# Six attention layers on one core: wider probability-value groups, row shifts in two steps, the length check's column as a step of its own, and a new order of steps

### Which function is being tuned?

```python
energy = jnp.einsum('bhsk,bhtk->bhst', Q, K)
lengths = jnp.sum(energy[:, :, 0, :] != 0, axis=-1)
energy = jnp.where(cols[None, None, None, :] >= lengths[:, :, None, None], -jnp.inf, energy)
if causal:                       # attention 2
    energy = jnp.where(cols[None, :] > cols[:, None], -jnp.inf, energy)
score = jax.nn.softmax(energy / jnp.sqrt(jnp.asarray(dk, energy.dtype)), axis=-1)
out = jnp.einsum('bhst,bhtk->bhsk', score, V) * m
```

### What does the change do?

- pvg takes eight heads at once: two groups a unit, each of 16 matmul calls, where there were four of 8. `pt` has five buffers instead of four. (The trace shows each float32 matmul call as two records, so "x16" is a group of 8 calls.) An ACT exponential waits for the group that used its buffer.
- nmt: DVE writes the rounded negated maximum straight from the transposed PSUM tile, and then from PSUM again the remaining part, with its sign turned; row SHIFT_R + 1 of the keys holds -1 instead of 1. POOL issues the first transfer after the first of the two steps. Before, there were three steps with a copy of the negated maximum in SBUF between them.
- DVE's work for the length check (`q0col`, `q0blk`) is a step "q0b" of its own with its own place in the tables. It was done at "e0".
- `mask0`, `mask0_t` and `pen_row` share memory with `on` and `xF`.
- Most places in PRE and POST are changed. The entries of attention 2 are shown; in attention 3 q0b stands at -7 and e0 at -6.3 as before.

```diff
--- before.py
+++ after.py
-PT_SLOTS = 4
+PT_SLOTS = 5
...
-    2: [("xtr", 0, -15.3), ("pq", 0, -14), ("pql", 0, -13.7), ("qin", 0, -9.3), ("pk", 0, -9.3),
-        ("kin", 0, -9.1), ("pkl", 0, -9), ("pen", 0, -8.6), ("e0", 0, -5.8), ("len", 0, -5.5),
-        ("kcp", 0, -3.1), ("qcp", 0, -2.9), ("qcp", 1, -2), ("kcp", 1, -0.25), ("pvv", 0, -0.2)],
...
+    2: [("xtr", 0, -15), ("pq", 0, -14), ("pql", 0, -13.7), ("qin", 0, -9.6), ("pk", 0, -9.3),
+        ("kin", 0, -9.1), ("pkl", 0, -9), ("pen", 0, -8.6), ("q0b", 0, -6.8), ("e0", 0, -5.8),
+        ("qcp", 0, -5.75), ("len", 0, -5.5), ("kcp", 0, -2.5), ("qcp", 1, -2.1), ("kcp", 1, 0.45),
+        ("pvv", 0, 0.5)],
...
         for i in range(2):
             add(8 * n + 4 * i + 4.6, "nmt", n, i)
             add(8 * n + 4 * i + LAG + 4.4, "pvout", n, i)
-        for c in range(QUADS):
-            add(8 * n + 2 * c + LAG + 2, "pvg", n, c, 2)
+            add(8 * n + 4 * i + LAG + 4, "pvg", n, i, 2)
...
-        negm_lo = sb("negm_lo", [16, 2, P])
+        maxm_lo = sb("maxm_lo", [16, 2, P])
...
+        mask0 = on[:, 0, :].bitcast(BF16).rearrange("p (f s) -> p f s", f=2)
+        mask0_t = on[:, 1, :].bitcast(BF16).rearrange("p (f s) -> p f s", f=2)
+        pen_row = xF[0:B, 0, :]
...
                             for row in (SHIFT_R, SHIFT_R + 1):
-                                sp.dma_start(raw_k[row:P:GROUP], t["ones"]).then_inc(rows_in, 16)
+                                sp.dma_start(raw_k[row:P:GROUP], t["ones" if row == SHIFT_R else "minus"]).then_inc(rows_in, 16)
...
                     elif kind == "e0":
 
-                        pe.wait_ge(q0_ready, nth(e))
+                        pe.wait_ge(q0_ready, nth(("q0b", n, 0)))
...
                     elif kind == "pvg":
 
-                        pe.wait_ge(exp_done, nth(("st", n, 2 * i + 1)))
+                        pe.wait_ge(exp_done, nth(("st", n, 4 * i + 3)))
                         if i == 0:
                             if a == 0:
                                 wait_out(pe, ("pvt", n, 0))
                                 wait_out(pe, ("pvt", n, 1))
                             else:
                                 wait_out(pe, ("pvv", n, 0))
-                        if i % 2 == 0:
-                            if count := nth(("pvout", n, i // 2)) - 1:
-                                pe.wait_ge(ote_ready, count)
-                        for kh in range(2):
-                            q0 = kh * P if a == 2 else 0
-                            for j in range(4):
-                                s = 4 * i + j
-                                at_p = (n * PAIRS + s // 2) % PT_SLOTS
-                                last = nc.tensor.matmul(ps_pv[32 * j:32 * j + 32, i % 2, q0:S], vaug[:, rot, kh, s, :],
-                                                        pt[:, at_p, s % 2, kh * S:(kh + 1) * S - q0],
-                                                        start=kh == 0, stop=kh == 1)
+                        if count := nth(("pvout", n, i)) - 1:
+                            pe.wait_ge(ote_ready, count)
+                        for c in range(2):
+                            for kh in range(2):
+                                q0 = kh * P if a == 2 else 0
+                                for j in range(4):
+                                    s = 8 * i + 4 * c + j
+                                    at_p = (n * PAIRS + s // 2) % PT_SLOTS
+                                    last = nc.tensor.matmul(ps_pv[32 * j:32 * j + 32, c, q0:S], vaug[:, rot, kh, s, :],
+                                                            pt[:, at_p, s % 2, kh * S:(kh + 1) * S - q0],
+                                                            start=kh == 0, stop=kh == 1)
...
                         if g >= PT_SLOTS:
                             m, p = divmod(g - PT_SLOTS, PAIRS)
-                            act.wait_ge(pv_done, nth(("pvg", m, p // 2)))
+                            act.wait_ge(pv_done, nth(("pvg", m, p // 4)))
                         used = 3 * P if a == 2 else 2 * S
                         nc.scalar.activation(pt[:, g % PT_SLOTS, :, 0:used], ps_st[:].rearrange("p j a b -> p j (a b)")[:, :, 0:used],
                                              ACT.Exp, scale=SCALE).then_inc(exp_done, 1)
                     elif kind == "pvout":
-                        act.wait_ge(pv_done, nth(("pvg", n, 2 * i + 1)))
+                        act.wait_ge(pv_done, nth(("pvg", n, i)))
 
                         wait_filled(act, ("otr", n - 1, i))
                         nc.scalar.activation(ote[:, i], ps_pv[:], ACT.Copy).then_inc(ote_ready, 1)
...
-                    elif kind == "e0":
+                    elif kind == "q0b":
                         wait_out(dve, ("pq", n, 0))
 
                         wait_filled(dve, ("e0", n - 1, 0))
...
 
                         if n > 0:
                             dve.wait_ge(*shifted(n - 1, i))
-                        out_of_bank(e, nc.vector.tensor_scalar(negm_t[:, i, :], bank[0:16, 0:P], FLOOR, -1.0, ALU.max, ALU.mult))
-                        if a > 0:
-                            wait_out(dve, e)
-                            link(nc.vector.tensor_copy(negm_hi[:, i, :], negm_t[:, i, :]))
-                            nc.vector.tensor_tensor(negm_lo[:, i, :], negm_t[:, i, :], negm_hi[:, i, :].bitcast(F32),
-                                                    ALU.subtract).then_inc(negm_split, 1)
+                        if a == 0:
+                            out_of_bank(e, nc.vector.tensor_scalar(negm_t[:, i, :], bank[0:16, 0:P], FLOOR, -1.0, ALU.max, ALU.mult))
+                        else:
+                            nc.vector.tensor_scalar(negm_hi[:, i, :], bank[0:16, 0:P], FLOOR, -1.0,
+                                                    ALU.max, ALU.mult).then_inc(negm_made, 1)
+                            dve.wait_ge(negm_made, nth(e, lambda m, j: attention(m) > 0))
+                            out_of_bank(e, nc.vector.scalar_tensor_tensor(maxm_lo[:, i, :], bank[0:16, 0:P], FLOOR,
+                                                                          negm_hi[:, i, :].bitcast(F32), op0=ALU.max, op1=ALU.add))
...
                     if kind == "nmt" and a > 0:
-                        pool.wait_ge(negm_split, nth(e, lambda m, j: attention(m) > 0))
+                        pool.wait_ge(negm_made, nth(e, lambda m, j: attention(m) > 0))
                         nc.gpsimd.dma_start(q_st[SHIFT_R:P:GROUP, rot, 4 * i:4 * i + 4, :], negm_hi[:, i, :].bitcast(F32)).then_inc(split_in[rot][i], 16)
-                        nc.gpsimd.dma_start(q_st[SHIFT_R + 1:P:GROUP, rot, 4 * i:4 * i + 4, :], negm_lo[:, i, :]).then_inc(split_in[rot][i], 16)
+                        wait_out(pool, e)
+                        nc.gpsimd.dma_start(q_st[SHIFT_R + 1:P:GROUP, rot, 4 * i:4 * i + 4, :], maxm_lo[:, i, :]).then_inc(split_in[rot][i], 16)
                     elif kind == "pb":
...
+        "minus": -np.ones((2, PAIRS, S), np.float32),
```

More of the change, by code:

```diff
@@ L77 @@
[L77 to L80, removed]
-    4: [("xtr", 0, -12.4), ("pq", 0, -11.2), ("pql", 0, -9.8), ("qin", 0, -9.6), ("pk", 0, -9.4),
-        ("pkl", 0, -9), ("kin", 0, -7.65), ("qcp", 0, -6.8), ("kcp", 0, -3.6), ("qcp", 1, -1.6),
-        ("kcp", 1, 0.75), ("pvv", 0, 2)],
@@ L84 @@
[L84 to L87, removed]
+    0: [("ldt", 0, -15.4), ("pq", 0, -9.55), ("pk", 0, -6.8), ("pk", 1, -5.9), ("pen", 0, -5.35),
+        ("pq", 1, -3.65), ("pvv", 0, 0.2), ("pvt", 1, 6.75), ("pvt", 0, 6.9)],
@@ new lines @@
+    1: [("ldt", 0, -17.8), ("xtr", 0, -16), ("qin", 0, -12.6), ("pq", 0, -9.5), ("pql", 0, -9.45),
+        ("kin", 0, -8.45), ("pk", 0, -6.5), ("pkl", 0, -5.25), ("qcp", 0, -1), ("pvv", 0, -0.9),
+        ("kcp", 0, -0.15), ("qcp", 1, 1.2), ("kcp", 1, 1.5)],
+    2: [("xtr", 0, -15), ("pq", 0, -14), ("pql", 0, -13.7), ("qin", 0, -9.6), ("pk", 0, -9.3),
+        ("kin", 0, -9.1), ("pkl", 0, -9), ("pen", 0, -8.6), ("q0b", 0, -6.8), ("e0", 0, -5.8),
+        ("qcp", 0, -5.75), ("len", 0, -5.5), ("kcp", 0, -2.5), ("qcp", 1, -2.1), ("kcp", 1, 0.45),
+        ("pvv", 0, 0.5)],
@@ new lines @@
+    3: [("ldn", 0, -20.3), ("xtr", 0, -14.8), ("ctr", 0, -14.3), ("pq", 0, -10.5), ("qin", 0, -9.95),
+        ("pql", 0, -9.7), ("kin", 0, -9.4), ("pk", 0, -9.15), ("pkl", 0, -8.8), ("pen", 0, -7.2),
+        ("q0b", 0, -7), ("e0", 0, -6.3), ("len", 0, -5.75), ("qcp", 0, -4.1), ("kcp", 0, -3.3),
+        ("qcp", 1, -1.7), ("kcp", 1, 1.1), ("pvv", 0, 1.5)],
+    4: [("xtr", 0, -12.4), ("pq", 0, -11.2), ("pql", 0, -9.8), ("qin", 0, -9.6), ("pk", 0, -9.4),
+        ("pkl", 0, -9), ("kin", 0, -7.35), ("qcp", 0, -6.1), ("kcp", 0, -2.6), ("qcp", 1, -1.6),
+        ("kcp", 1, 0.75), ("pvv", 0, 2.5)],
@@ L88 @@
+    5: [("ldn", 0, -22.7), ("clnA", 0, -17.8), ("clnB", 0, -16.9), ("ctr", 0, -14.3), ("xtr", 0, -10.5),
+        ("pq", 0, -9.8), ("pql", 0, -9.7), ("pk", 0, -9.2), ("pkl", 0, -8.6), ("kin", 0, -6.4),
```

(28 more changed lines are left out.)

### Where does the old version spend its time?

One profiled execution on the slowest core, in us unless ns is written; L12 is line 12 of the kernel. 1 busy time (PEld: TensorE's weight loads), 2 busy tenths in 40 slices (PEclk: granted clock), 3 DMA queues, 4 the chain that ended last, 5 costly groups with the idle time before them and its releaser, 6 DMA issues.

```text
span 2993.1 us, 57648 instructions
## 1 busy us (share of the span) xinstructions
PE 2741.8 (92%) x22720; PEld 1969.4 (66%) x22720; DVE 1894.8 (63%) x3789; ACT 1559.3 (52%) x2129; POOL 757.4 (25%) x838
## 2 busy tenths in 40 slices
PE   7999998999999999888888888888788899999999
PEld 5666665567777777666565555556555567777777
DVE  5666665555555555767667888887565676555542
ACT  1333333555555554545455565556555666666663
POOL 0011111233333322322223444443122222111111
PEclk9999999899999999989899999989888999999999
DMA  2210102443333343544544544434644553453330
GB/s 91 79 40 26 32 23 34 59 75 51 51 51 59 50 56 45 78 51 67 70 67 67 85 66 66 65 54 68 100 55 56 73 76 54 73 69 59 61 52 15
DMA packets 145968, 177.28 MB, mean 59 GB/s; under 512 B 59404, under 2 KB 66204, under 8 KB 145693
## 3 DMA queue, kind: packets, MB, share of 16 engines
q1 hardware_dynamic: 99622, 170.82, 35.9%
q0 software_dynamic: 46080, 2.79, 1.9%
HBM read 39.67 MB, written 4.19 MB: 15 GB/s over the span
## 4 chain that ended last, share of the span: by engine, by line
PE 73%; DVE 12%; DMA 7%; issue 3%; ACT 3%; SPq 1%; POOL 1%; ACTq 0%; DVEq 0%
PE ps_pv L694 10%; PE ps_nat L521 9%; PE ps_misc L753 9%; PE ps_misc L623 8%; PE ps_st L542 7%; PE ps_misc L775 7%; DMA q_st<-negm_lo 6%; PE ps_misc L649 4%; PE ps_misc L726 4%; DVE mx L1022 4%; PE ps_misc L705 3%; PE ps_nat L525 2%; PE ps_st L546 2%; PE ps_misc L743 2%; ACT pt L858 2%
## 5 line engine op out<-in xcount | busy, mean ns | idle before, releaser
L858 ACT ACTIVATE pt<-ps_st 128x1024 f32<-128x1024 f32 (+1 forms) x768 | 758.0, 987 | 680.9 <-PE ps_st L546 326.9
L1022 DVE TENSOR_REDUCE mx<-ps_nat 128x4 f32<-128x1024 f32 x640 | 780.2, 1219 | 472.7 <-PE ps_nat L521 344.5
L542 PE MATMUL ps_st<-q_st,k_st 51*128 51x256 f32 (+1 forms) x2560 | 333.9, 340 | 124.3 <-DMA q_st<-negm_lo 81.0
L694 PE MATMUL ps_pv<-pt,vaug 128*32 128x256 f32 (+1 forms) x6144 | 423.7, 396 | 0.0
L542 PEld LDWEIGHTS ps_st<-q_st,k_st 51*128 51x128 f32 x2560 | 199.8, 193 | 303.2 <-issue 148.9
L521 PE MATMUL ps_nat<-k_st,q_st 49*128 49x256 f32 (+1 forms) x2560 | 283.5, 299 | 54.1 <-DVE mx L1022 29.6
L1157 POOL TENSOR_TENSOR rstd<-var,half_pow 128x2 f32<-128x2 f32 x144 | 103.0, 716 | 832.3 <-DVE var L909 832.2
L1132 POOL DMA_DIRECT2D q_st<-negm_hi x160 | 97.6, 610 | 815.9 <-DVE negm_lo L1033 815.9
L753 PE MATMUL ps_misc<-xF,weights 128*128 128x256 f32 x1152 | 282.9, 389 | 2.0 <-ACT xF L872 1.4
L521 PEld LDWEIGHTS ps_nat<-k_st,q_st 49*128 49x128 f32 x2560 | 209.4, 197 | 81.6 <-DVE mx L1022 25.3
L694 PEld LDWEIGHTS ps_pv<-pt,vaug 128*32 128x32 f32 x6144 | 166.4, 113 | 131.2 <-issue 33.1
(11 more groups left out here) (118 smaller groups left out, 4232.6 us busy)
## 6 DMA issues: line engine op xcount, KB each, us to landing
qk<-upper SPq DMA_DIRECT2D x640, 128.0 KB, 4.7
qk<-lower SPq DMA_DIRECT2D x320, 128.0 KB, 5.2
weights<-in_weights SPq DMA_DIRECT2D x19, 512.0 KB, 5.9
cT<-in_ctx_t SPq DMA_DIRECT2D x32, 256.0 KB, 3.9
cn<-in_ctx SPq DMA_DIRECT2D x32, 256.0 KB, 2.8
xT<-in_x_t SPq DMA_DIRECT2D x16, 256.0 KB, 3.3
xn<-in_x SPq DMA_DIRECT2D x16, 256.0 KB, 2.8
out<-xn SPq DMA_DIRECT2D x16, 256.0 KB, 3.1
```

What stands on the lines that cost most here:

```text
L542: return nc.tensor.matmul(ps_st[:, j, kh, 0:S - q0], lhs, rhs, start=kh == first, stop=last)
L694: last = nc.tensor.matmul(ps_pv[32 * j:32 * j + 32, i % 2, q0:S], vaug[:, rot, kh, s, :], pt[:, at_p, s % 2, kh * S:(kh + 1) * S - q0], st ...
L858: nc.scalar.activation(pt[:, g % PT_SLOTS, :, 0:used], ps_st[:].rearrange("p j a b -> p j (a b)")[:, :, 0:used], ACT.Exp, scale=SCALE).the ...
L1022: last = nc.vector.reduce_max(out, ps_nat[:], AX)
```

### How long did it take before?

| what | value |
|---|---|
| median of 3 runs | 3028.54 us (3007.97 to 3031.79) |
| profiled execution, own time | 2994.87 us |
| its span | 2993.1 us |
| mean granted PE clock | 0.962 |
| PE busy | 2741.8 us (92%) |
| DVE busy | 1894.8 us (63%) |
| ACT busy | 1559.3 us (52%) |
| POOL busy | 757.4 us (25%) |
| PE busy, 1450 to 1900 us (attention 3) | 376.57 of 450 us |
| DVE busy, 1450 to 1900 us | 362.08 of 450 us |
| PE busy, 2450 to 2940 us (attention 5) | 486.51 of 490 us |

### What happened to the run time?

The edit saved 3.5% of the run time.

| | before | after |
|---|---|---|
| median, us | 3026.44 (3007.97 to 3031.79, 4 runs) | 2919.70 (2905.21 to 2922.05, 4 runs) |
| span of the profiled execution, us | 2993.1 | 2917.0 |
| PE busy, us | 2741.8 | 2692.2 |
| DVE busy, us | 1894.8 | 1818.0 |
| mean granted PE clock, profiled execution | 0.962 | 0.967 |

The ratio is 0.9648, with a 95% interval of 0.9596 to 0.9700: 3.5% or 107 us faster. The profiled execution of before, 2994.87 us, is quicker than all its timed runs, and its clock is above all of theirs, so the two spans differ by 76 us only. (The clocks of before's timed runs are those of 16 runs beside the first experiments, 3010.34 to 3036.41 us.)

What follows compares the result with a forecast made beforehand. The prediction took PE to bound the kernel, busy for 2741.8 of 2993.1 us. Savings of 27, 20 and 25 us made 72, less about 10 for busy DVE: 3028.5 - 62 = 2966 us, range 2925 to 3012 us.

Steps and rivals of the forecast that it cites:

- e0: Not a run: a step in PRE and POST; the forecast put the length check's column ahead of it, for 20 us.
- The new places, counted as nothing: Changed places in PRE and POST: should save a little more, or cost it; nothing was counted.
- Groups of eight, 27 us: Attentions 1, 3, 4 and 5: two changeovers fewer in each of 64 units, 0.21 us each, save 27 us.
- The length check's column, 20 us: PE waits 28.9 us for q0blk; with its step placed earlier, 20 us of that come back.
- The shift in two steps, 25 us: PE's 29 waits for the shift's remaining part: transfer 0.5 to 1.5 us earlier without the copy, saving 25 us.
- The way to a slower kernel, 3060 us: pt buffers come free later, DVE and ACT starve, 192 groups cost 0.3 us more each: about 3060 us; slower chance 0.04.

Runs made afterwards that it cites:

- the first experiments: Groups of eight alone, the column's own step alone, new places alone, and all three steps in old places, against the kernel before: 3053.09, 3018.41, 2990.77, 3004.66 us.

### Why the prediction missed its range

The forecast was 2966 us, within 2925 to 3012; the time was 2919.7. The direction was right, and the gain was 107 us instead of 62.

**Main cause.** The new places gain 1.1% by themselves and turn the groups of eight from a loss of 1.0% into a gain of 1.5%; the shorter shift step adds 1.2%. The changes of steps that the forecast was added up from brought 16 us without the new places, and the places brought the rest on top of them. With the new places alone the kernel took 2990.8 us (1.1% off). With all the changes of steps in the old places it took 3004.7 us (0.6% off). Together they took 3.5% off. Within the new places the parts add up: 1.1% for the places, 1.5% for the groups of eight (2972.7 us with groups of four), 1.2% for the shift in two steps (2959.1 us with three) make 3.8%, which the interval of 0.9596 to 0.9700 doesn't tell from 3.5%. In the old places the groups of eight alone cost 1.0% (3053.1 us), while the shift in two steps with the length check's column as its own step brought 1.6% on top of them. So it is the groups, and not the shift, whose worth turns with the places.

**The new places, counted as nothing: this step failed.** The prediction said that the new places should save a little more or cost it, and put them at nothing. They brought 30 us alone and 2.9%, 87 us, on top of the three steps. Wide groups change what each slot holds. A group of 1.0 us stood in every second slot and gave DVE its 1.22 us for the row maximum and ACT its 1.02 us for the exponential. Groups of eight take it from one slot in four and double it in another. With the groups alone, PE waited 0.68 us at a slot of attention 0 that held 0.60 us of transposes, and 19.7 us in all from 60 to 460 us, where it had not waited; with the new places 8.8 us of these are left. That is shown for attention 0. For the later attentions the gain of the places is measured, and its way is argued from the same picture.

**Groups of eight, 27 us: the sum was right by accident.** The forecast took the difference between a group of 1.00 us behind a score product and one of 0.79 us behind a mask product for the cost of changing over, 0.21 us for each of 128 changeovers, and nothing where a mask product stands ahead. That reading was wrong. In attention 0 groups stand behind a mask product too and take 1.00 us. The 0.79 us belong to attention 2 alone, whose groups leave out 128 of the 256 query columns for the second half of the keys. Measured were 0.14 us for each of 192 merged groups (1.86 for 2 x 1.00 us, 1.44 for 2 x 0.79 us), which is again 27 us. At the end they were worth 44 us in the new places (24 to 65 with the intervals) and minus 33 in the old ones. In the old places it was PE's idle time that grew, by 57 us in the profiled executions.

**The clock, not in the sum: this step was missing.** After a 2.04 us wait of PE in the kernel before, the granted clock stood at 0.50, the 1.2 GHz level, and products took 1.51 us for 0.86. Timed runs of before (16, beside the first experiments) have mean clocks of 0.945 to 0.957, those of after 0.964 to 0.972. With 0.950 and 0.967 the time at the half level is 2 x 0.050 x 3020 = 302 us and 2 x 0.033 x 2918 = 193 us, and half of the difference, 55 us, is an estimate of the most that the clock gave: up to half of the gain. (It is the most, as time in which PE waits at the half level loses nothing.) The two profiled executions, 0.962 and 0.967, are closer: of the 76 us between them 26 are PE's idle time (251.3 and 224.8 us), 27 the products, and at most 17 the clock by the same estimate. Runs of before among themselves bear the estimate out: at 0.955 one took 3010.3 us, at 0.945 another 3036.4 us, 26 us apart where it gives 30. The Trainium skill (TensorE: Matmul & The Clock Gate, section What's actually happening) describes two rates of the array's clock that follow how busy PE has been; the trace agrees, with 1.00 and 0.50. What share of the higher clock is due to fewer waits and what to their other spread was not isolated.

**The length check's column, 20 us: wrong.** As a step of its own and nothing else it gave 0.2%, with an interval that holds zero. PE's 28.9 us wait for it only fell to 22.1 us there. The wait did vanish in the kernel after (1.1 us), but with the new places alone, without this step, it was 4.5 us, and with the early step but three shift steps it was 15.9 us. So the early turn alone neither removes the wait nor is needed to shorten it. No run leaves this step out of the kernel after: what it gives there stays open. If the parts add up, the sum above leaves -0.3% for it, with a margin of about 0.9% to either side.

**The shift in two steps, 25 us: the size was near, the way was not.** It brought 36 us (17 to 55 with the intervals). The forecast had all of it come from PE's wait for the transfer, 0.5 to 1.5 us in each of 29 waits (which is 15 to 44 us, not 40). That wait fell from 81.0 to 57.4 us between before and after, but most of the fall is not the shift's: putting the three steps back into the kernel after brought it to 65.4 us only, 8 us more, and groups of eight alone, with the old shift, had it at 54.1 us. What was left out is DVE: the copy had a mean of 0.63 us in attention 2 and 0.76 in attention 3, against 0.22 undisturbed, because it stretched to 1.27 us beside POOL's addition, and the two new steps never took over 0.280 us. DVE was busy for 48 us less than with the three steps back, and PE idle for 24 us less. That the first follows into the second through the row maxima and the length check is argued, not isolated.

**The way to a slower kernel, 3060 us.** The kernel with groups of eight alone took 3053.1 us, near that number. The cause was close to the one named (PE waits behind the burst), but it wasn't the `pt` buffers: no exponential waits for a probability-value group in that trace. What is seen is the slots left without a group, and ACT, which waited 184.5 us instead of 42.1 for the end of a group to copy it out, with PE's waits for exponentials at 81.0 us instead of 41.1. In the new places ACT's wait is still 140.0 us and PE's 63.3 us.

### What carries over to other kernels?

In a kernel that runs a fixed order on every engine, ask of each piece of work that is moved or merged what it was covering where it stood: a merge that saves time on the bound engine can lose more in the slots it leaves. Judge such a change only after the order is laid out anew, and judge the new order with the change in. Small DVE operations that follow each other from SBUF to SBUF beside GpSimd work deserve a look at their longest duration, not the median; reading PSUM again may be cheaper than a copy. And before the difference of two durations is taken for a fixed cost, see whether the two do the same amount of work.

### What did the runs show of the hardware?

- A 16x128 copy on DVE, 0.216 us in the median, took up to 1.287 us (in the row shown 1.27 us, while POOL was adding two SBUF tensors); operations of the same size that read PSUM took 0.266 to 0.280 us in all of 160 executions.
- Joining two groups of column-tiled products saved 0.14 us of 2.00 and of 1.58 us.
- Executions of one kernel differed by nearly 1% (3010.34 to 3036.41 us), along with their mean granted clock (0.955 to 0.945).
